# Attention operands as two fp32r parts in row tiles of 64 rows, placed on chip instead of three bf16 parts through memory

## What was changed

`project_and_split`, its scratch in memory and its bf16 parts are gone. `attend` now projects and turns four sides (keys of both halves, then queries of both halves), rounds each to fp32r (`high`) and takes the remainder (`low`). Two fp32r matmuls with a matrix of zeros and ones (`place`) put them into 32 rows for each head, in which the four products high-high, low-high, high-low, low-low meet. ScalarE copies the placed tile twice, each time keeping one head's 32 rows in each half of the partitions; in the other 32 rows stand the shift rows for the maxima. So a matmul of a head contracts 64 rows. The heads are visited in such an order that score and maximum, issued one after the other, lie in opposite halves. The values get their bias by a matmul with ones, and ScalarE copies them out.

```diff
+TERMS = 4
+ROWS = 2 * TERMS * HD
+    QUERY, KEY = 0, 1
+    SIDES = ((KEY, 0), (KEY, 1), (QUERY, 1), (QUERY, 0))
+    PLACED = [(i, j) for j in range(GROUPS) for i in range(3)] + [(3, j) for j in range(GROUPS)]
+    FIRST = 3
+    BETWEEN = [("place", 3), ("place", 4), ("place", 5), ("value", 0), ("place", 6), ("place", 7), ("place", 8), ("value", 1)]
+    BETWEEN += [("place", t) for t in range(9, len(PLACED))]
+    MOVES = [(t, side) for side in range(2) for t in range(FIRST)]
+    MOVES += [(t, side) for t in range(FIRST, len(PLACED)) for side in range(2)]
+    SCORE_HEADS, MAX_HEADS = (0, 2, 1, 3), (2, 0, 3, 1)
...
-        ident = sb("b_ident", [P, P], BF16)
+        high, low = sb("a_high", [P, len(SIDES), N], F32R), sb("a_low", [P, len(SIDES), N], F32R)
+        place = sb("a_place", [P, 2, 2, GROUPS * P], F32R)
+        q, k_ = sb("b_q", [P, PAIRS, SEQ], F32R), sb("b_k", [P, PAIRS, SEQ], F32R)
...
         def tile_at(m):
             u, i = divmod(m, STEPS)
-            return u, i // (2 * UQ), i // 2 % UQ, i % 2
+            if u == 0:
+                half, i = divmod(i, STEPS // 2)
+                return u, MAX_HEADS[2 * half + i % 2], i // 4, i // 2 % 2
+            return u, MAX_HEADS[i % GH], i // GH // 2, i // GH % 2
+        def rows_of(h):
+            return slice(h // 2 * ROWS, h // 2 * ROWS + ROWS)
+        def pair_of(j, h):
+            return 2 * j + h % 2
...
         def _(sp):
-            def load(j):
-                for s in range(PARTS):
-                    sp.dma_start(q[rows, j], by_row[0][:, s, heads]...).then_inc(operands_loaded[j], 16)
-                    sp.dma_start(k_[rows, j], by_row[1][:, :, heads]).then_inc(operands_loaded[j], 16)
...
                 for s in range(SHIFTS):
-                    sp.dma_start(q[PRODUCT_ROWS + s:PRODUCT_ROWS + s + 1, j, :, half * N:(half + 1) * N],
-                                 shift_t[s * GH:(s + 1) * GH, u % 2]).then_inc(shift_loaded[u % 2], 16)
+                    for h in range(2):
+                        sp.dma_start(q[(1 - h) * ROWS // 2 + s::ROWS, pair_of(j, h), half * N:(half + 1) * N].bitcast(F32),
+                                     shift_t[s * GH + h:(s + 1) * GH:2, u % 2]).then_inc(shift_loaded[u % 2], 16)
...
         def _(pool):
+            nc.gpsimd.memset(place[:].bitcast(F32), 0.0).then_inc(cleared, 1)
+            for z, part, slot in (...):                      # eight copies
+                nc.gpsimd.tensor_copy(place[:, z, part]...[:, :, slot * HD:(slot + 1) * HD], by_head).then_inc(place_ready, 1)
+            for i in range(len(SIDES)):
+                nc.gpsimd.tensor_tensor(low[:, i], turned[:, i], high[:, i].bitcast(F32), ALU.subtract).then_inc(low_ready, 1)
...
         def _(act):
+            def read_placed(t, side):
+                if z == KEY:
+                    nc.scalar.activation(k_[:, pair_of(j, side), k * N:(k + 1) * N], score_ps[:, t % BANKS], ACT.Identity,
+                                         bias=unit_rows[:, 1 - side:2 - side], scale=kept_rows[:, side:side + 1]).then_inc(place_read, 1)
+                else:
+                    nc.scalar.activation(q[:, pair_of(j, side), k * N:(k + 1) * N], score_ps[:, t % BANKS], ACT.Copy,
+                                         scale=kept_rows[:, side:side + 1]).then_inc(place_read, 1)
...
         def _(pe):
+            def place_rows(t):
+                for part, source in enumerate((high, low)):
+                    last = nc.tensor.matmul(score_ps[:, t % BANKS], place[:, z, part, j * P:(j + 1) * P], source[:, i],
+                                            start=(part == 0), stop=(part == 1))
...
             def max_tile(m):
-                nc.tensor.matmul(max_ps[:, m % BANKS], q[0:PRODUCT_ROWS, j, hh, first:first + P],
-                                 k_[0:PRODUCT_ROWS, j, hh, keys * N:(keys + 1) * N], ...)
+                nc.tensor.matmul(max_ps[:, m % BANKS], q[rows_of(hh), pair_of(j, hh), first:first + P],
+                                 k_[rows_of(hh), pair_of(j, hh), keys * N:(keys + 1) * N], ...)
...
+            for t in range(FIRST):
+                place_rows(t)
             for m in range(LEAD):
                 beside(m)
+                if m % 2 and m // 2 < len(BETWEEN):
+                    what, n = BETWEEN[m // 2]
+                    (place_rows if what == "place" else project_values)(n)
             for u in range(UNITS):
                 for kb in range(CPB):
-                    for h in range(GH):
+                    for at, h in enumerate(SCORE_HEADS):
...
-                        nc.tensor.matmul(score_ps[:, n % BANKS], k_[0:PRODUCT_ROWS + SHIFTS, j, h, kb * P:(kb + 1) * P],
-                                         q[0:PRODUCT_ROWS + SHIFTS, j, h, half * N:(half + 1) * N], ...)
+                        nc.tensor.matmul(score_ps[:, n % BANKS], k_[rows_of(h), pair_of(j, h), kb * P:(kb + 1) * P],
+                                         q[rows_of(h), pair_of(j, h), half * N:(half + 1) * N], ...)
                         beside(n + LEAD)
```

More of the change, by code:

```diff
@@ L65, in wait_apart @@
     engine.sem_inc(passed, 1)
[L68 to L189, removed]
@@ L217, in attend @@
         misc_ps = ctx.enter_context(nc.psum_tensor("b_misc_ps", [P, N], F32))
-        q, k_, v, identf, attended = (held[n] for n in ("q", "k", "v", "ident", "attended"))
-        ident = sb("b_ident", [P, P], BF16)
+        identf, attended = held["ident"], held["attended"]
+        w, bias = sb("a_w", [P, 5, P]), sb("a_bias", [P, 4])
+        early = sb("b_early", [P, 12, N])
+        cos, sin = (early[:, 2 * i:2 * i + 2].rearrange("p k n -> p (k n)") for i in range(2))
+        xt = sb("a_xt", [P, 2, N])
@@ new lines, in attend @@
+        ones = sb("a_ones", [1, P])
+        cos_part, sin_part = early[:, 4:6], early[:, 6:8]
+        turned = early[:, 8:12]
+        high, low = sb("a_high", [P, len(SIDES), N], F32R), sb("a_low", [P, len(SIDES), N], F32R)
+        place = sb("a_place", [P, 2, 2, GROUPS * P], F32R)
+        unit_rows, kept_rows = sb("a_unit_rows", [P, 2]), sb("a_kept_rows", [P, 2])
+        q, k_ = sb("b_q", [P, PAIRS, SEQ], F32R), sb("b_k", [P, PAIRS, SEQ], F32R)
+        v = sb("b_v", [P, CPB, HEADS, VW])
@@ L226, in attend @@
+        bv = shift_t[0:1, 1]
         by_token = sb("b_by_token", [P, 2, UQ, GH])
-        outs, inverses = sb("b_outs", [P, 2, N]), sb("b_inverses", [P, 2, N])
-        ident_ready, consts_loaded = sem("b_ident_ready"), sem("b_consts_loaded")
+        outs, inverses = sb("b_outs", [P, 2, N]), xt
+        x_loaded = [sem(f"a_x_loaded{k}") for k in range(2)]
+        angles_loaded = [sem(f"a_angles_loaded{k}") for k in range(2)]
+        weights_loaded = [sem(f"a_weights_loaded{z}") for z in range(2)]
@@ new lines, in attend @@
+        value_weights_loaded, bias_loaded = sem("a_value_weights_loaded"), sem("a_bias_loaded")
+        ident_loaded, sums_loaded = sem("a_ident_loaded"), sem("a_sums_loaded")
+        cleared, place_ready, rows_ready = sem("a_cleared"), sem("a_place_ready"), sem("a_rows_ready")
+        ones_set = sem("a_ones_set")
+        projected, angled, turned_ready = sem("a_projected"), sem("a_angled"), sem("a_turned_ready")
+        high_ready, low_ready = sem("a_high_ready"), sem("a_low_ready")
+        placed, place_read = sem("a_placed"), sem("a_place_read")
@@ L230, in attend @@
+        value_done, value_read = sem("a_value_done"), sem("a_value_read")
+        consts_loaded = sem("b_consts_loaded")
         w_loaded, w_split = sem("b_w_loaded"), sem("b_w_split")
-        operands_loaded = [sem(f"b_operands_loaded{j}") for j in range(GROUPS)]
         shift_loaded = [sem(f"b_shift_loaded{k}") for k in range(2)]
@@ L248, in tile_at, with moved @@
             u, i = divmod(m, STEPS)
-            return u, i // (2 * UQ), i // 2 % UQ, i % 2
+            if u == 0:
[6 more added lines that the diff above has]
+            return 2 * j + h % 2
+        def moved(t):
+            return 1 + max(at for at, move in enumerate(MOVES) if move[0] == t)
         misc_order = [("turn", 0), ("turn", 1)]
@@ L260, in _ @@
         def _(sp):
+            sp.dma_start(w[:, 2:4], io["w0"][:, 2:4]).then_inc(weights_loaded[KEY], 16)
             for k in range(2):
-                for z in range(2):
-                    sp.wait_ge(held["parts_stored"][z][k], 16)
-            sp.wait_ge(held["rows_set"], 2)
-            by_row = [scr["parts"][z].rearrange("(s d h) t -> d s h t", s=PARTS, d=HD) for z in range(2)]
-            def load(j):
-                heads = slice(j * GH, (j + 1) * GH)
-                for s in range(PARTS):
-                    rows = slice(s * PARTS * HD, (s + 1) * PARTS * HD)
-                    sp.dma_start(q[rows, j], by_row[0][:, s, heads].unsqueeze(1).broadcast_to([HD, PARTS, GH, SEQ])).then_inc(operands_loaded[j], 16)
-                    sp.dma_start(k_[rows, j], by_row[1][:, :, heads]).then_inc(operands_loaded[j], 16)
```

(136 more changed lines are left out.)

54 lines of the change are left out of this document (24 added, 30 removed).

## The computation

```python
q = x @ wq.T + bq; k = x @ wk.T + bk; v = x @ wv.T + bv      # split into 16 heads of 8
q = q * cos + rotate_half(q) * sin
k = k * cos + rotate_half(k) * sin
scores = jnp.einsum('bhqd,bhkd->bhqk', q, k) / jnp.sqrt(8.)
attn = jax.nn.softmax(scores, axis=-1)
out = jnp.einsum('bhqk,bhkd->bhqd', attn, v)
x = layernorm(x + out @ wo.T + bo)
# then: ReLU feed-forward, retention with 8 heads, coupling network, each with a layernorm
```

## Where the time went without the edit

| | before |
|---|---|
| time, median of 3 runs | 468.98 us (467.63 to 469.06) |
| time of the profiled execution | 469.33 us |
| its span (core 3, the slowest; cores 460.1 to 467.5) | 467.5 us |
| PE busy | 391.1 us, 84% |
| DVE busy | 280.0 us, 60% |
| ACT busy | 226.8 us, 49% |
| POOL busy | 81.8 us, 18% |
| DMA | 13.64 MB |
| granted TensorE clock, 24 to 60 us | 0.50 |
| granted TensorE clock, 75 to 272 us (steady attention) | 1.00 |
| granted TensorE clock, 272 to 290 us | 0.72 |

### One profiled run, no edit

The page is one execution under the profiler, slowest core; times in us unless marked ns, Lnnn a source line. Parts: engine busy times, 40 slices in busy tenths (PEclk is TensorE's granted clock), DMA queues, the critical chain, the costliest instruction groups (busy, mean ns, idle before and its releaser), DMA issues. The chain is left out here.

```text
span 467.5 us, 6562 instructions; the slowest of 8 cores (460.1 to 467.5 us)
## 1 busy us (share of the span) xinstructions
PE 391.1 (84%) x2422; PEld 210.3 (45%) x2422; DVE 280.0 (60%) x596; ACT 226.8 (49%) x447; POOL 81.8 (18%) x91
## 2 busy tenths in 40 slices
PE   4403989999999999999998968867999999994772
PEld 1200113233232423333332256545999999993531
DVE  5812999887888788787850004344544455686335
ACT  1210007667667677676678812415555534652332
POOL 6520000001010030601010131223333324222000
PEclk9955558999999999999999969979999999995755
DMA  6135529200000000000000000000000000000000
GB/s 186 44 120 149 158 74 314 63 1 1 1 2 1 1 2 0 3 0 2 2 1 2 1 0 0 2 1 1 1 1 1 1 0 1 1 0 3 0 0 22
DMA packets 9232, 13.64 MB, mean 29 GB/s; under 512 B 2896, under 2 KB 6832, under 8 KB 8496
## 3 DMA queue, kind: packets, MB, share of 16 engines
q1 hardware_dynamic: 8192, 11.52, 8.0%
q10 hardware_dynamic: 1008, 1.71, 1.2%
HBM read 11.32 MB, written 1.84 MB: 28 GB/s over the span
## 5 line engine op out<-in xcount | busy, mean ns | idle before, releaser
L336 ACT ACTIVATE b_probs<-b_score_ps 128x512 f32<-128x512 f32 x256 | 134.8, 606 | 102.6 <-PE b_score_ps L467 102.6
L377 DVE TENSOR_REDUCE b_half_max<-b_max_ps 128x1 f32<-128x512 f32 x256 | 158.3, 682 | 29.7 <-PE b_max_ps L403 29.7
L403 PE MATMUL b_max_ps<-held_k,held_q 96*128 96x512 bf16 x256 | 107.6, 424 | 28.2 <-DMA held_k<-scratch_parts 23.5
L467 PE MATMUL b_score_ps<-held_q,held_k 98*128 98x512 bf16 x256 | 95.7, 387 | 2.5 <-ACT b_probs L336 2.3
L454 PE MATMUL b_out_ps<-b_probs,held_v 128*9 128x512 f32 x512 | 66.9, 595 | 1.5 <-ACT b_outs L321 0.6
L403 PEld LDWEIGHTS b_max_ps<-held_k,held_q 96*128 96x128 bf16 x256 | 25.4, 99 | 74.9 <-DVE b_half_max L377 36.8
L467 PEld LDWEIGHTS b_score_ps<-held_q,held_k 98*128 98x128 bf16 x256 | 25.1, 101 | 70.9 <-ACT b_probs L336 38.8
L301 POOL TENSOR_TENSOR held_attended<-b_outs,b_inverses 128x512 f32<-128x512 f32 x8 | 10.4, 1299 | 228.4 <-ACT b_inverses L327 228.4
L1008 DVE SCALAR_TENSOR_TENSOR d_state<-d_state,held_keep,d_ps 128x512 f32<-128x512 f32 x14 | 10.5, 748 | 30.6 <-PE d_ps L1085 29.6
L847 ACT ACTIVATE d_qkv<-d_ps 128x256 f32<-128x256 f32 x32 | 11.9, 382 | 29.8 <-DVE d_by_sin L920 29.8
L1027 PE MATMUL d_ps<-held_w_high,held_xt_high 128*128 128x512 f32 x48 | 21.5, 448 | 1.1 <-POOLq L817 1.1
(11 more groups left out here) (164 smaller groups left out, 508.1 us busy)
## 6 DMA issues: line engine op xcount, KB each, us to landing
held_q<-scratch_parts SPq DMA_DIRECT2D x12, 192.0 KB
held_k<-scratch_parts SPq DMA_DIRECT2D x12, 192.0 KB
scratch_parts<-a_parts SPq DMA_DIRECT2D x4, 384.0 KB, 2.6
b_wqkv<-in_wqkv SPq DMA_DIRECT2D x1, 1536.0 KB, 9.5
a_xt<-in_xT SPq DMA_DIRECT2D x2, 256.0 KB, 6.7
a_cos<-in_cos ACTq DMA_DIRECT2D x1, 512.0 KB, 7.8
a_sin<-in_sin ACTq DMA_DIRECT2D x1, 512.0 KB, 8.4
held_w<-in_w SPq DMA_DIRECT2D x2, 256.0 KB, 8.2
```

The source lines that it names most:

```text
L336: nc.scalar.activation(probs[:, n % PROBS], score_ps[:, n % BANKS], ACT.Exp, scale=float(1.0 / np.sqrt(np.float32(HD)))).then_inc(probs_re ...
L377: nc.vector.tensor_reduce(half_max[:, u % 2, hh, qb, keys:keys + 1], max_ps[:, m % BANKS], AX.X, ALU.max).then_inc(max_read, 1)
L403: nc.tensor.matmul(max_ps[:, m % BANKS], q[0:PRODUCT_ROWS, j, hh, first:first + P], k_[0:PRODUCT_ROWS, j, hh, keys * N:(keys + 1) * N], st ...
L467: nc.tensor.matmul(score_ps[:, n % BANKS], k_[0:PRODUCT_ROWS + SHIFTS, j, h, kb * P:(kb + 1) * P], q[0:PRODUCT_ROWS + SHIFTS, j, h, half * ...
```

## Expected

It took memory waits to bound the start and TensorE the steady stretch, with VectorE pacing afterwards. Terms 24 - 2 + 19 + 1 = 42 us gave 427 us, with 8 chances in 10 for 411 to 447 us.

## On the chip

The edit hardly moved the run time (+0.48%).

The changed kernel takes 470.04 us (median of 20 runs, 468.40 to 471.26) against 468.01 us of the kernel before (median of 20); the ratio is 1.0048, 95% interval 1.0032 to 1.0063. So it is slower by half a per cent, where 427 us had been forecast.

What follows compares the result with a forecast made beforehand.

Steps and rivals of the forecast that it cites:

- The trip through memory goes: Before the first maximum: dropping stores and loads back moves it from 42.99 to about 19 us, 24 us earlier.
- The placing runs beside the first 44 maxima: Between first maximum and first score: placing the other groups runs beside maxima of about 0.6 us each, may cost 2 us.
- The type costs nothing: Steady stretch: fp32r matmuls follow each other in 0.23 us, one column in a cycle, so no added cost.
- Score and maximum overlap on opposite halves: Steady stretch: if they overlap, eight matmuls need about 1.2 us instead of 1.85, TensorE some 0.65 us a step.
- VectorE then sets the pace: Steady stretch: about 0.70 us a step with seam work, 0.09 us saved over 212 steps, 19 us.
- The last 44 steps: End of the attention, after the last maxima: steps go by ScalarE's pace and give perhaps 1 us.
- The way to a slower kernel: Steady stretch: no overlap, clock at 0.8, step about 1.0 us, 42 us lost, 489 us; slower given 0.04.
- a clock of 0.72 behind the attention: Stages after the attention: earlier profile row taken as example of denser work drawing a lower granted clock.

## Afterwards

### Why the prediction was wrong

The forecast was 427 us, 42 us faster than before; the kernel takes 470.04 us, 1.0048 times the time before (1.0032 to 1.0063). The main cause that nothing was gained, shown by runs: with the maxima in row tiles of 64 rows the granted TensorE clock stayed at 0.50 through the first 44 maxima, the ones that run ahead of the scores. There TensorE now has placing matmuls to do besides and is the engine that sets the pace, and 17.1 of the 20.3 us that the shorter start had won were given back. Most of the 17.1 us hangs on the clock. These 44 maxima take 27.4 us before the change and 44.5 after; 34.4 us with 52 extra matmuls that held the clock at 1.00; 36.1 us on two cores of the changed kernel itself whose clock rose at about 34 us; and 31.0 to 33.0 us with all 128 rows in those 44 maxima alone, where the clock was 0.88 and 0.97 in the two stretches between 24 and 48 us on the slowest core. That last kernel took 457.39 us, 0.9752 times the time before (0.9698 to 0.9807), some 3% better than the change as it stands. Its first maxima are those of the sum of two heads, so it is a probe; a form with the right maxima was not run. At the raised clock, too, these 44 maxima still take some 4 to 7 us more than before.

The forecast missed by more than this. Of the 42 us between the 42 it promised and the 0.1 that the marks show, 17.9 lie in the steady stretch, 15.1 in the first 44 maxima, 5.2 behind the last maximum and 3.7 in the start.

Point by point:

- *The trip through memory goes, and the first maximum starts 24 us earlier, at about 19 us.* Right in kind: it starts at 22.73 in place of 42.99 us, 20.3 us earlier. The work that takes the place of the trip took 3.7 us more than put down.
- *The placing runs beside the first 44 maxima and may cost 2 us there.* This is the step that failed first. It cost 17.1 us: first maximum to first score took 27.4 us before and 44.5 us after. The forecast took VectorE's 0.6 us for each maximum as the pace, and did not ask at which clock TensorE would do its added work. Before the change the clock was 0.50 there too and cost little, as VectorE reduced 32 maxima in 19.23 us without a gap. Afterwards two maxima and a placing took TensorE 1.88 us at half clock, against 1.29 us for VectorE's two reductions, and VectorE waited 0.58 us each time. With extra matmuls that kept the clock at 1.00 the same cycle, the extra matmul included, took 1.33 us; the first score came 10.1 us earlier and the kernel took 462.19 us (0.9876 times the time before, 0.9832 to 0.9919). The half clock is not all of the 1.88 us: at the same clock the cycle took 1.71 us with 128 rows in the maxima, as the matmuls then followed each other without holes.
- *The type costs nothing, since fp32r matmuls follow each other in 0.23 us.* Right for a stream of them: with all 128 rows they came 0.23 us apart. It missed the latency. A weight load takes 184 ns on average against 97 to 100 ns before, and a first matmul's record is 0.49 us against 0.39. In a block that holds only scores the fourth waits until ScalarE has read the first; it starts 1.18 us after the first where it was 1.07, the outputs start 0.42 us later where it was 0.32, and the block takes 2.59 us in place of 2.37. With all 128 rows it takes 2.59 us too, so this comes with the type and not with the row tiles.
- *Score and maximum overlap on opposite halves.* Right: both start at 117.61 us. With 128 rows in all of them the block was 3.02 us, with the row tiles it is 2.72, so the overlap is worth 0.30 us in a block without seam work against the same type without it, and 13.1 us in the steady stretch. The Trainium skill, in the page "TensorE: Matmul & The Clock Gate", section "Why this matters for your kernels", says that matmuls in distinct row groups run concurrently, with starts at most 4 ns apart; the trace agrees, with starts 0.00 to 0.01 us apart.
- *VectorE then sets the pace at 0.70 us a step, 19 us in all.* This failed too, and by more. A step takes 168.5 us / 212 = 0.795 us, as against 0.800 before: 1.1 us in all. The forecast added up busy times and left out the loop through the banks. Between two blocks of outputs there are four scores and four maxima, but three banks for each, so the fourth score waits until ScalarE has read the first (1.18 us after its start) and the fourth maximum until VectorE has (1.31 us). Then the outputs take TensorE for another 1.4 us with the change of tile form, and VectorE runs out of work for 0.23 us a block. With both readers on half the width and TensorE's work unchanged, the fourth score came after 0.97 us and the block took 2.45 us. Before the change the loop was hidden: eight matmuls took 1.75 us one after the other, longer than the readers needed. And only four of the eight blocks of a unit (32 steps) are free of seam work; these gained 0.09 to 0.12 us each, while the four with the small matmuls that turn the maxima and spread the sums cost 0.25 us more than before in all, so eight blocks take 25.6 us after and 25.75 before. What lengthened the seams was not followed.
- *The last 44 steps give perhaps 1 us.* They cost 4.2 us. Eleven blocks by 0.22 us are 2.4 us, from the latency above; and the clock, 1.00 there before until the end of the scores, fell for a while on five of eight cores (0.73 between 250 and 260 us on the slowest), which took 39.0 us for this stretch where the other three took 36.3. With 128 rows everywhere it stayed at 1.00 on all cores and that stretch was 2.9 us shorter at the same length of block. The small matmuls at the end took 0.8 us less than before, when the clock had fallen by then.
- *The way to a slower kernel: no overlap and a lower clock in the steady stretch, 489 us.* The clock was indeed where the loss came from, but at the start and not in the steady stretch, where it stood at 1.00; and the overlap took place. The row it was drawn from, a clock of 0.72 behind the attention, was no sign of denser work either: TensorE was busy 13.38 of 18.00 us there, and in the steady stretch, at 1.00, 58.03 of 60.00 us. That case had been given 4 chances in 100, with a range of 411 to 447 us, too narrow for a sum of two gains of which each rested on the pace of one engine.

The terms, as measured: 20.3 - 17.1 + 1.1 - 4.2 = 0.1 us. What stays open is the last half per cent of the medians: the profiled executions of the two kernels are even. Cores of the changed kernel differ by 9 us with the moment at which their clock rises in the lead (two cores with 0.69 to 0.74 there ended at 457.7 and 458.0 us, the slowest with 0.50 at 467.1 us), and in each of the 20 executions the slowest core had a mean clock of 0.879 to 0.883, as in the profiled one the cores have that stood at 0.50 through the lead and fell once more at the end; how far that explains the half per cent was not tried.

### What to carry to other kernels

Before adding work to TensorE in a stretch where its granted clock is 0.50, count that work at half speed: the clock costs nothing as long as another engine paces the stretch, and everything once TensorE does. Row tiles were not free in this respect: beside full-row matmuls in the lead they went with the low clock and cost more than they gave, in the steady stretch their overlap was worth 13.1 us. So it can pay to use them only where two streams really meet; a kernel that does so with right results was not run here. And when a block is shortened, look for the loop through the buffers that the long block had hidden: number of banks, reader's time and matmul latency against the tiles of a block.

### What the runs showed of the hardware

- For some 50 us (24 to about 73) the granted clock was 0.50, its level of 1.2 GHz, though TensorE's records leave no gap until 57 us and from 65 us on (64-row maxima between 128-row placing matmuls, later 64-row maxima and scores alone). The starts do leave holes: 0.72, 0.60 and 0.56 us apart in the lead, where 128-row matmuls at that clock started 0.43 us apart. With the maxima on 128 rows, the same program reached 1.00 (2.4 GHz) within that stretch on every core. The Trainium skill, in "TensorE: Matmul & The Clock Gate", section "What's actually happening", explains the low clock as the default, which activity of the engine releases; here a busy share of 12.00 in 12.00 us went with the low level, so the busy share in a profile, which counts each matmul's way through the array, doesn't tell which level is granted.
- On three of eight cores the clock did rise for part of the lead in the changed kernel (means of 0.69 to 0.74 in windows there), with the same instructions, and their 44 maxima took 36.1, 36.1 and 40.2 us in place of 44.5. What tips it was not settled. Empty rows alone do not hold the clock down: in the steady stretch the same 64-row matmuls ran at 1.00.
- A clock once risen is not safe: after the lead had run at 1.00, the first blocks of 64-row scores and maxima had 0.55 between 60 and 66 us on the slowest core (0.50 to 0.72 on all), behind waits of TensorE for VectorE of 0.95, 0.56 and 0.40 us, before the steady stretch went back to 1.00.
- 64-row fp32r matmuls in opposite halves started together. Behind the outputs the first pair took 0.34 us (117.61 to 117.94), the next 0.23 us (117.94 to 118.17), as one matmul does in a stream. With 128 rows the first matmul of a block took 0.34 us too, so this is not the price of the row tiles; the records of the weight loads are 0.18 us long.
